# Three chunks' output products move into the last group of attention, and routing's buffers are laid out in another order

## What was changed

AHEAD rises from 2 to 3. The products of chunks 0, 1 and 2 no longer stand after attention's last "W"; they are made one tile (two matmuls) at a time in the last group's empty "F" places 3 to 14. VectorE still multiplies two chunks at the end of attention (WEIGHTED), and the third in step 1 of routing's loop. The rows buffer moves behind the other routing buffers and its four parts are used in reverse order; `summed` of chunk 1 waits until all of attention's "W" products are done (the routing buffers lie where attention's exponentials lay).

```diff
-            xz_out=[...], step_taken=sem("step_taken"), oT_ready=sem("oT_ready"),
+            xz_out=[...], step_taken=sem("step_taken"), pv_done=sem("pv_done"),
+            oT_ready=sem("oT_ready"),
...
-AHEAD = 2
+AHEAD, AHEAD_AT, WEIGHTED = 3, 3, 2
...
-            for n in range(AHEAD):
+            for n in range(WEIGHTED):
                 weighted(dve, feed, route, n)
...
                     elif kind == "F":
                         if fill < NI * GROUPS:
                             fill_buffer(fill)
+                        elif 0 <= fill - NI * GROUPS - AHEAD_AT < AHEAD * CT:
+                            n, t = divmod(fill - NI * GROUPS - AHEAD_AT, CT)
+                            if n + t == 0:
+                                pe.wait_ge(wo_in, 16)
+                            times_wo(pe, psum, c, route, n, (t,))
                         fill += 1
...
             for unit in range(NU * GROUPS - LAG, NU * GROUPS):
                 weigh(unit)
-            pe.wait_ge(drained, NI * GROUPS)
-            pe.wait_ge(wo_in, 16)
-            for n in range(AHEAD):
-                times_wo(pe, psum, c, route, n)
...
         RU = 4
-        rows = sb("rows", [P, RU, CT, ROWW])
         hT = sb("hT", [P, 2, DK, CH])
-        stats = sb("stats_r", [P, CT, 6])
-        ve = sb("ve_r", [P, 2, CT])
         lmax = sb("lmax", [P, CT])
...
+        rows = sb("rows", [P, RU, CT, ROWW])
+        stats = sb("stats_r", [P, CT, 6])
+        ve = sb("ve_r", [P, 2, CT])
...
-                own = rows[:, n % RU]
+                own = rows[:, RU - 1 - n % RU]
                 wait(dve, wo_ready, n + 1)
...
                 wait(dve, sent[n % RU], 16 * CT * (n // RU))
+                if n == 1:
+                    dve.wait_ge(link["pv_done"], STRIPS * NU * GROUPS)
                 dve.tensor_tensor(own[:, :, 0:D], psum[...], feed["xz"][:, n % RESIDUALS],
                                   ALU.add).then_inc(x1_ready, 1)
...
-                if n + 1 >= AHEAD and not absent(n + 1):
+                if n + 1 >= WEIGHTED and not absent(n + 1):
                     weighted(dve, feed, route, n + 1)
```

More of the change, by code:

```diff
@@ L195, in build @@
             parts_out=[sem(f"parts_out{u}") for u in range(2)], v_out=[sem(f"v_out{u}") for u in range(2)],
-            xz_out=[sem(f"xz_out{u}") for u in range(2)], step_taken=sem("step_taken"), oT_ready=sem("oT_ready"),
+            xz_out=[sem(f"xz_out{u}") for u in range(2)], step_taken=sem("step_taken"), pv_done=sem("pv_done"),
+            oT_ready=sem("oT_ready"),
             sent=[sem(f"sent{u}") for u in range(4)], tiles_set=sem("tiles_set"))
@@ L759, in attention @@
         step_ready, step_taken = sem("step_ready"), link["step_taken"]
-        masked, pv_done, oT_ready = sem("masked"), sem("pv_done"), link["oT_ready"]
+        masked, pv_done, oT_ready = sem("masked"), link["pv_done"], link["oT_ready"]
         def sync(sp):
@@ L1225, in deviation @@
                 wait(pool, var_ready, n + 1)
-                pool.tensor_scalar(ve[:, n % 2], rows[:, n % RU, :, D + 3], EPS, None, ALU.add).then_inc(ve_ready, 1)
+                pool.tensor_scalar(ve[:, n % 2], rows[:, RU - 1 - n % RU, :, D + 3], EPS, None, ALU.add).then_inc(ve_ready, 1)
                 wait(pool, ve_ready, n + 1)
-                pool.tensor_tensor(rows[:, n % RU, :, D + 3], ve[:, n % 2], c["minus_half"][:, :], ALU.pow
+                pool.tensor_tensor(rows[:, RU - 1 - n % RU, :, D + 3], ve[:, n % 2], c["minus_half"][:, :], ALU.pow
                                    ).then_inc(rstd_ready, 1)
@@ L1239, in deal @@
                         out_offset=bass.IndirectOffsetOnAxis(ap=slot[:, n % RU, t:t + 1].bitcast(U32), axis=0),
-                        in_=rows[:, n % RU, t], in_offset=None).then_inc(sent[n % RU], 16)
+                        in_=rows[:, RU - 1 - n % RU, t], in_offset=None).then_inc(sent[n % RU], 16)
             def one(n):
@@ L1262, in gate @@
                 for t in range(CT):
-                    last = act.activation(exps[:, t], shifted[:, t], ACT.Exp, scale=rows[:, n % RU, t, D + 3:D + 4])
+                    last = act.activation(exps[:, t], shifted[:, t], ACT.Exp, scale=rows[:, RU - 1 - n % RU, t, D + 3:D + 4])
                 last.then_inc(exp_ready, 1)
@@ L1283, in turn_h @@
                     for t in range(CT):
-                        mm = pe.transpose(psum[:, 4 + k, t * P:(t + 1) * P], rows[:, n % RU, t, k * P:(k + 1) * P],
+                        mm = pe.transpose(psum[:, 4 + k, t * P:(t + 1) * P], rows[:, RU - 1 - n % RU, t, k * P:(k + 1) * P],
                                           ident[:, :])
```

## What the kernel has to compute

```python
def attn(x, ln_w, ln_b, wq, wk, wv, wo):
    y = layernorm(x) * ln_w + ln_b
    q, k, v = (einsum('bsd,hde->bhse', y, w) for w in (wq, wk, wv))
    scores = einsum('bhse,bhte->bhst', q, k) / 4 + causal
    attn = einsum('bhst,bhte->bshe', softmax(scores), v).reshape(8, 1024, 256)
    return attn @ wo + x

def ffn(h, w_red, wg, W1, b1, W2, b2):
    t = h.reshape(-1, 256)
    gates = softmax((t @ w_red) @ normalised(wg).T)
    score, idx = gates.max(1), gates.argmax(1)
    return (gelu(t @ W1[idx] + b1[idx]) @ W2[idx] + b2[idx]) * score

x = x + attn(layernorm(x), ...)
x = x + ffn(layernorm(x), ...)
```

## The kernel as it stood

| | |
|---|---|
| time, median of 3 runs | 1428.86 us (1427.56 to 1431.3) |
| the profiled execution | 1435.29 us, span 1433.6 us |
| PE, DVE, ACT, POOL busy | 94%, 78%, 67%, 32% of the span |
| granted TensorE clock, mean | 0.972 |

### Profiler output for the unedited kernel

The page is one execution under the profiler, slowest core; times in us unless marked ns, Lnnn a source line. Parts: engine busy times, 40 slices in busy tenths (PEclk is TensorE's granted clock), DMA queues, the critical chain, the costliest instruction groups (busy, mean ns, idle before and its releaser), DMA issues.

```text
span 1433.6 us, 47861 instructions
## 1 busy us (share of the span) xinstructions
PE 1341.4 (94%) x18797; PEld 907.1 (63%) x18797; DVE 1117.0 (78%) x3166; ACT 959.2 (67%) x1929; POOL 455.9 (32%) x836
## 2 busy tenths in 40 slices
PE   6999989999999999999999999999998679999996
PEld 3666644555555555555555555554787579999996
DVE  6888879999999899999998998985586745555553
ACT  4777736878888788888887888878321155555552
POOL 3222512322232323232322223232376712222222
PEclk9999988999999999999999999999999789999998
DMA  6999854667777674757475665745677332222220
GB/s 195 291 302 317 273 157 63 115 131 155 131 159 137 137 122 79 122 86 127 82 121 87 105 103 99 102 78 168 213 249 238 135 95 69 68 74 66 74 68 23
DMA packets 161215, 194.04 MB, mean 135 GB/s; under 512 B 60509, under 2 KB 125022, under 8 KB 157792
## 3 DMA queue, kind: packets, MB, share of 16 engines
q1 hardware_dynamic: 141312, 163.00, 52.1%
q0 software_dynamic: 6480, 16.92, 3.3%
q10 hardware_dynamic: 13200, 11.06, 2.7%
HBM read 112.77 MB, written 78.27 MB: 133 GB/s over the span
## 4 chain that ended last, share of the span: by engine, by line
PE 80%; DVE 5%; DMA 3%; SPq 3%; issue 3%; POOL 3%; ACT 2%; ACTq 0%; DVEq 0%; POOLq 0%
PE psum L1052 17%; PE psum L1030 16%; PE psum L996 16%; PE psum L1633 9%; PE psum L1646 9%; PE psum L647 8%; PE psum L658 4%; DVE masked_row L963 3%; POOL dealt L1237 2%; ACT pT L901 2%; SPq L120 1%; SPq L118 1%; PE psum L1621 1%; PE psum L637 1%; DMA qst<-rsum_dram 1%
## 5 line engine op out<-in xcount | busy, mean ns | idle before, releaser
L963 DVE CUSTOM_DVE_ANT_0 masked_row<-psum,causal 128x128 bf16<-128x128 f32 (+7 forms) x1024 | 714.3, 753 | 66.3 <-PE psum L996 63.0
L901 ACT ACTIVATE pT<-psum 128x512 f32<-128x512 f32 (+2 forms) x1248 | 618.1, 577 | 132.0 <-PE psum L1030 124.3
L1030 PE MATMUL psum<-qst,kst 99*32 99x512 bf16 (+14 forms) x6144 | 418.6, 315 | 24.4 <-ACT pT L901 17.4
L996 PE MATMUL psum<-kst,qst 96*32 96x512 bf16 (+14 forms) x6144 | 400.9, 319 | 11.6 <-DVE mneg L963 8.1
L1052 PE MATMUL psum<-pT,vst 128*32 128x512 f32 (+3 forms) x3072 | 338.1, 490 | 1.9 <-issue 1.1
L996 PEld LDWEIGHTS psum<-kst,qst 96*32 96x32 bf16 x6144 | 188.1, 97 | 158.7 <-DVE mneg L963 71.6
L841 POOL TENSOR_SCALAR_AFFINE_SELECT pT<-pT 128x512 f32<-128x512 f32 x256 | 161.8, 638 | 376.9 <-ACT pT L901 376.9
L1030 PEld LDWEIGHTS psum<-qst,kst 99*32 99x32 bf16 x6144 | 181.7, 95 | 158.0 <-ACT pT L901 85.8
L1633 PE MATMUL psum<-hT_m,vst 128*128 128x128 f32 x1136 | 139.4, 276 | 0.0
L1518 POOL DMA_INDIRECT out<-aT,token_m x71 | 69.8, 984 | 205.7 <-DVE aT L1563 201.6
L1646 PE MATMUL psum<-w_sb,gT 128*128 x568 | 134.4, 380 | 0.0
(11 more groups left out here) (137 smaller groups left out, 1223.2 us busy)
## 6 DMA issues: line engine op xcount, KB each, us to landing
qst<-qparts SPq DMA_DIRECT2D x192, 128.0 KB, 6.1
kst<-kparts SPq DMA_DIRECT2D x192, 128.0 KB, 6.4
attn_dram<-oT SPq DMA_DIRECT2D x64, 256.0 KB, 5.5
qparts<-parts SPq DMA_DIRECT2D x64, 192.0 KB, 4.8
kparts<-parts SPq DMA_DIRECT2D x32, 384.0 KB, 5.3
rows_m<-dealt SPq DMA_DIRECT2D x71, 130.0 KB, 2.1
xt<-L_attn_x_in SPq DMA_DIRECT2D x16, 512.0 KB, 6.1
xz_dram<-xz SPq DMA_DIRECT2D x16, 512.0 KB, 4.5
```

Of the source, the lines that this page charges most:

```text
L901: act.activation(pT[:, n % 3, h0:h0 + nh, 0:cols], psum[:, 4 + number % SB, 0:nh * cols].rearrange("p (h n) -> p h n", h=nh), ACT.Exp, sca ...
L963: dve.tensor_tensor_reduce(masked_row[:, buf, a * cols:(a + 1) * cols], flat[:, at0:at0 + cols], causal[:, S - cols:S], -1.0, 3e38, ALU.ad ...
L996: mm = pe.matmul(dst[c0:c0 + STRIP, at0 + t0:at0 + end], q[:, c0:c0 + STRIP], kst[0:KROWS, slot, h, t0:end], start=True, stop=(t1 < cols o ...
L1030: mm = pe.matmul(psum[c0:c0 + STRIP, 4 + number % SB, a * cols + skip:(a + 1) * cols], kst[0:MROWS, slot, h0 + a, j * P + c0:j * P + c0 + ...
```

## Forecast, written ahead of the run

The prediction took ScalarE to bound attention's last group, then SyncE's queue, the last sums' load and later chunks' loads. Its terms, 2.6 - 1.5 + 2.5 = 3.6 us gained, gave 1425.2 us, range 1419.5 to 1430.5.

## Timing with the edit

New time over old: 1.0116, so slower.

The kernel after takes 1445.3 us in the median (1443.07 to 1449.45) against 1430.08 us before (1427.56 to 1433.23): ratio 1.0116, 95% interval 1.0089 to 1.0143, so 13 to 20 us lost. The profiled execution took 1444.72 us, its span is 1443.0 us. Single executions of one kernel differ by some microseconds (twenty further runs of the kernel before lay between 1425.4 and 1436.72 us), and they differ ahead of the change too: attention's last group began at 987.72 us in the profile before and at 983.17 us after.

What follows compares the result with a forecast made beforehand.

Steps and rivals of the forecast that it cites:

- the prediction charged 1.5 us: Attention's last group: 1 us for the twelve tiles plus 0.5 us for a stall at chunk 2; attention ends 1.5 us later.
- twelve tiles of 0.45 us (7.17 / 16) ... mostly covered by ScalarE's work; I charge 1 us: Attention's last group: 5.4 us of tiles go into empty places, mostly covered by ScalarE's work; 1 us charged.
- the prediction's own 3.6 us for chunk 2's four tiles: Behind attention: chunk 2's products taken away too, 3.6 us at the rate of the 7.17 us.
- The way to the other side: Last group: TensorE stands for chunk 2's load and product, attention and sums end 6 us later; about 1433.5 us, slower 0.07.
- The prediction put chunk 2's first tile near 999 us: Middle of the last group: tile needed about 999 us, its last load issued at 994.81 us; only a small stall possible.
- little of the time removed behind attention reaches the end: Behind attention: 7.17 and 3.6 us of products go, but later loads set the pace; net gain 3.6 us.
- 2.6 us through an earlier load of the last sums: SyncE's queue behind attention: the sums go out near 1017.6 us, 2.6 us earlier, before attention's 1.5 us delay.
- 2.5 us through an earlier start of chunk 0: Routing behind attention: TensorE and GpSimd start chunk 0 about 6 us earlier, of which 2.5 us is counted.
- the loads of the later chunks: Behind the sums: loads of chunks 8 to 15 keep SyncE's queue busy and set the pace; slack won only in part.

## Review

### Why the prediction was wrong

- **Main cause.** The products went from a stretch where they cost next to nothing into one where TensorE had almost no room. Attention's last group grew from 23.16 to 36.25 us, by 13.1 us, where the prediction charged 1.5 us: twelve tiles held TensorE 1.06 us each, and it waited 1.15 us for chunk 2; TensorE's idle time in the group stayed the same (2.84 and 2.90 us). At most 1.7 us of the growth was a lower clock in the group's first 5.0 us. With only chunks 0 and 1 made there the group took 31.1 us and the kernel 1436.36 us (1430.19 before); with one matmul of eight of those two chunks 24.7 us and 1429.59 us (1431.36 before). With only the buffers in their new order the kernel took 1431.99 us against 1430.19.
- **The step that failed: "twelve tiles of 0.45 us (7.17 / 16) ... mostly covered by ScalarE's work; I charge 1 us".** It has two errors. The size: 7.17 us were two chunks, so eight tiles and sixteen matmuls; a tile was 0.90 us back to back, as the prediction's own 3.6 us for chunk 2's four tiles say, and between scores it measured 1.06 us. Twelve make 12.7 us, not 5.4. The cover: TensorE's waits for ScalarE were taken for room. TensorE's matmuls were busy 20.36 of the group's 23.20 us. The waits before ScalarE summed to 10.3 us for weight loads, but only to 1.1 us for the score matmuls themselves; the matmuls were idle for 2.84 us in all, so at least 7.5 of those 10.3 us passed while a matmul ran. Both engines were over 85% busy, and eight tiles of 1.06 us (8.5 us) lengthened the group by 8.0.
- **On how room is read.** The Trainium skill ("Perfetto Trace Analysis", section "Identifying the Most-Contended Engine") says that matmul busy time does not tell well how close TensorE is to its roofline, and that its headroom is judged by MFU (the matmul work done, over the peak) and the share of weight loads. What a stretch can still take is another question, and for it the weight loads misled here: they were busy 7.48 of 23.20 us, which looks like two thirds free, and the matmuls' 2.84 us of idle time were nearer to what could be filled.
- **The way to the other side was named, too small and for the smaller part of its reason.** It was "TensorE stands in the last group for chunk 2's load", at 1433.5 us. The prediction put chunk 2's first tile near 999 us, 11 us behind the group's start. In the profile after, its rows let TensorE go on at 1003.03 us, 19.9 us after the start, and VectorE had stood 6.71 us for the load:

```profile
1001.75 1.23 DVE L1128 TENSOR_TENSOR aT<-kst,qst 128x1024 f32<-128x1024 f32 x1 [6.71 <-DMA qst<-rsum_dram]
```

  TensorE had been kept busy by eight tiles until then, so its stand was 1.15 us. The wait is a floor of its own: with one matmul of eight left per chunk, chunk 2 included, TensorE stood 6.18 us and the kernel still took 1439.98 us against 1430.19. Chunk 2 out of the group gave 5.1 us of the group back.
- **Right in its direction: little of the time removed behind attention reaches the end.** The prediction counted 2.6 us through an earlier load of the last sums and 2.5 us through an earlier start of chunk 0. The change got 0.1 us (144.8 to 144.7 us from attention's end to the experts), and the sums landed 1.3 us later behind attention's end, not earlier. The reason was named only in half a sentence, the loads of the later chunks. From the start of chunk 4's loads, just behind attention's last store, to the landing of chunk 15's it took 105 to 109 us in eight kernels, whether the products stood behind attention, in the group or nearly nowhere. The sums were a red herring: sent ahead of chunks 4 and 5, they held VectorE no more, and the kernel took 1444.12 us with 1431.36 us before, no better than the change itself. What sets the loads' pace, their issuing, their transfer or in part the buffers that VectorE releases, was not tried apart.
- **The sum as measured**, from the two profiled executions: 13.1 us (group) - 0.1 us (behind it) = 13.0 us, of the 15.2 us between the medians. The experts took 0.9 us longer in the profile after (278.9 us for 277.9); the rest isn't placed.

### What to carry to other kernels

An empty place in an engine's program is not idle time: before work is moved into it, take the engine's busy time in that very stretch, and count one unit of the moved work from rows whose number of tiles is known. A wait seen on weight loads need not be room for matmuls. Work that stands beside a long stream of loads can already be free; look at what starts the stream (here the last store of attention) and leave alone what stands behind it, because here whatever delayed that start cost its full length.

### What the runs showed of the hardware

- TensorE's granted clock fell after short stands, though not after each. With one matmul of eight left, TensorE stood 6.18 us; in the 5.6 us after it the granted clock was 0.50 and eight weighing matmuls took 1.92 us where they take 1.03 us before:

```profile
998.00:1003.60 5.60, 5.60 (x34) 1.58 (x34) 1.58 (x8) 3.15 (x6) 0.00 (x0) 0.50 0.53 197
```

  Ahead of the last group TensorE stood 1.43 us in the kernel after, and the next 5.0 us ran at 0.66; before, it stood 1.29 us there and the whole group ran at 1.00. In the kernel after, TensorE was busy only 4.44 of the 7.40 us behind attention, and the next 8.60 us ran at 0.50:

```profile
1019.40:1026.80 7.40, 4.44 (x48) 3.88 (x44) 3.38 (x8) 3.40 (x7) 0.88 (x1) 0.90 0.53 156
1026.80:1035.40 8.60, 8.60 (x32) 7.78 (x33) 3.84 (x18) 0.00 (x0) 4.64 (x6) 0.50 0.73 233
```

  0.50 is the lower of two levels, 1.2 of 2.4 GHz; the Trainium skill ("TensorE: Matmul & The Clock Gate", "Part 1: The HAM clock gate") names the same two, and the trace agrees. Behind attention the stretch to the experts was no longer for it (144.7 us, 144.8 before); behind the 6.18 us stand TensorE was busy all 5.6 us, in a group that had grown to 34.4 us.
- A product of 128 x 256 in fp32 shows as two records in the trace: 48 records for twelve tiles of two matmuls. Reading the records as matmuls, or matmuls as tiles, halves the price.
- A load could take far longer to land than to issue. In the kernel after, chunk 2's last load was issued at 992.46 us in 0.57 us, and the product that waits for it started on VectorE at 1001.75 us, 9.3 us later; the sums took 13.2 us behind two chunks' loads. Whether the loads queued ahead of them are the reason no run tried.
